# Four biases as bfloat16 parts in a 128-row tile, in place of 2-row float32r matmuls

**Profiler page.** One profiled execution on the slowest core, in us unless ns is written; L12 is line 12 of the kernel. 1 busy time (PEld: TensorE's weight loads), 2 busy tenths in 40 slices (PEclk: granted clock), 3 DMA queues, 4 the chain that ended last, 5 costly groups with the idle time before them and its releaser, 6 DMA issues.

```text
span 2438.0 us, 53401 instructions
## 1 busy us (share of the span) xinstructions
PE 2295.3 (94%) x16218; PEld 2117.9 (87%) x16218; DVE 1713.8 (70%) x5479; ACT 1483.9 (61%) x4831; POOL 382.5 (16%) x556
## 2 busy tenths in 40 slices
PE   6899999999999999999999999999999999999985
PEld 5788988988988988988988988988988988988985
DVE  5577777677777677777677777677777677777663
ACT  4556665556665556665556765556765556765551
POOL 0011111111111111111111111111111111111111
PEclk8899999999999999999999999999999999999997
DMA  5111222211222211222211222211222211222100
GB/s 167 46 37 39 62 62 62 46 42 37 62 62 62 46 42 37 62 62 62 46 42 36 62 62 62 46 42 36 62 62 62 47 42 36 62 62 62 38 19 14
DMA packets 132682, 128.45 MB, mean 53 GB/s; under 512 B 22052, under 2 KB 132648, under 8 KB 132648
## 3 DMA queue, kind: packets, MB, share of 16 engines
q1 hardware_dynamic: 132648, 128.03, 21.3%
HBM read 39.86 MB, written 12.58 MB: 22 GB/s over the span
## 4 chain that ended last, share of the span: by engine, by line
PE 82%; DVE 8%; ACT 4%; issue 4%; SPq 1%; POOL 1%; DVEq 0%; DMA 0%; ACTq 0%; POOLq 0%
PE bank L421 11%; PE bank L436 9%; PE bank L422 9%; PE bank L423 9%; PE bank L431 8%; PE bank L432 8%; PE bank L552 5%; PE bank L531 4%; PE bank L440 4%; PE bank L548 4%; PE bank L549 3%; PE bank L516 3%; DVE stat_b L990 1%; PE bank L591 1%; PE bank L648 1%
## 5 line engine op out<-in xcount | busy, mean ns | idle before, releaser
L717 ACT ACTIVATE prob<-prob,nmax 128x256 f32<-128x256 f32 x768 | 380.0, 497 | 0.0
L888 DVE CUSTOM_DVE_ANT_0 prob<-bank,adj_in 128x256 f32<-128x256 f32 x768 | 279.2, 420 | 52.6 <-PE bank L531 38.7
L431 PE MATMUL bank<-h_hi,w_hi 128*128 128x256 f32 x1152 | 296.8, 286 | 16.6 <-ACT h_hi L753 15.0
L712 ACT ACTIVATE junk<-prob 128x256 bf16<-128x256 f32 x768 | 309.7, 407 | 4.5 <-DVE nmax L888 2.8
L1072 POOL TENSOR_TENSOR ex<-ex,adjT 128x256 f32<-128x256 f32 x128 | 93.1, 749 | 1311.3 <-ACT ex L792 1311.3
L432 PE MATMUL bank<-h_hi,w_lo 128*128 128x256 f32 x1152 | 290.0, 281 | 0.0
L775 ACT ACTIVATE m_hi<-bank 128x512 fp32r<-128x512 f32 x192 | 113.8, 593 | 264.0 <-PE bank L436 264.0
L911 DVE TENSOR_TENSOR qk_part<-bank,qk_part 128x512 fp32r<-128x512 f32 x384 | 246.5, 683 | 32.2 <-ACT qk_part L728 28.6
L728 ACT ACTIVATE qk_part<-bank 128x512 fp32r<-128x512 f32 x384 | 206.3, 589 | 102.8 <-PE bank L531 101.6
L905 DVE TENSOR_SCALAR prob<-prob,rsum 128x256 f32<-128x256 f32 x768 | 251.0, 390 | 6.8
L431 PEld LDWEIGHTS bank<-h_hi,w_hi 128*128 128x128 f32 x1152 | 217.9, 189 | 24.4 <-ACT h_hi L753 21.1
(11 more groups left out here) (128 smaller groups left out, 6087.8 us busy)
## 6 DMA issues: line engine op xcount, KB each, us to landing
stack<-qk_part SPq DMA_DIRECT2D x1152, 64.0 KB, 2.0
xin<-in_x_dram SPq DMA_DIRECT2D x32, 384.0 KB, 3.8
x<-in_x_dram SPq DMA_DIRECT2D x32, 384.0 KB, 3.5
out_dram<-cz SPq DMA_DIRECT2D x32, 384.0 KB, 2.6
adj_in<-in_adj_dram SPq DMA_DIRECT2D x32, 256.0 KB, 2.7
prob<-in_L_gnn_Wq_dram SPq DMA_DIRECT2D x3, 192.0 KB, 2.5
prob<-in_L_gnn_Wk_dram SPq DMA_DIRECT2D x3, 192.0 KB, 3.7
prob<-in_L_gnn_Wv_dram SPq DMA_DIRECT2D x3, 192.0 KB, 4.3
```

Source lines behind the costliest of these rows:

```text
L431: pe.matmul(o, lh, rh, start=k == 0, stop=False)
L712: act.activation(junk[:, n, :], prob[:, g % 2, h % 2, n, :], ACT.Abs, accum_out=asum[:, h, n:n + 1]).then_inc(s_abs, 1)
L717: act.activation(p, p, ACT.Exp, bias=nmax[:, h, n:n + 1], scale=-1.0, accum_out=esum[:, h, n:n + 1]).then_inc(s_exp, 1)
L888: dve.tensor_tensor_reduce(prob[:, g % 2, i, n, :], bank[h % 2][:, n * N:(n + 1) * N], adj_in[:, n, :], -2.0, 3.0e38, ALU.add, ALU.min, nm ...
```

**Starting point.**

| what | before |
|---|---|
| time, median of 3 (lowest to highest) | 2436.58 us (2435.46 to 2438.55) |
| the profiled execution: its span | 2438.0 us |
| TensorE (PE) busy | 2295.3 us, 94% |
| VectorE (DVE) busy | 1713.8 us, 70% |
| ScalarE (ACT) busy | 1483.9 us, 61% |
| GpSimd (POOL) busy | 382.5 us, 16% |
| share of the chain that ended last | PE 82%, DVE 8%, ACT 4%, issue 4% |
| 1000 to 1076 us, one steady turn: PE, DVE, ACT busy | 73.36, 55.08, 47.55 us |
| granted TensorE clock in that stretch | 1.00 |

**Computes.**

```python
def _L0_gnn_ref(x, spatial_encoding, edge_encoding, Wq, Wk, Wv, bv, Wo, bo):
    ...
    v = (x @ Wv.T + bv).reshape(b, n, NUM_HEADS, HEAD)
    bias = (spatial_encoding + edge_encoding)[:, None]
    scores = jnp.einsum('bqhd,bkhd->bhqk', q, k) * scale + bias
    row_nonzero = jnp.any(scores != 0, axis=-1, keepdims=True)
    scores = jnp.where(row_nonzero, scores, -jnp.inf)
    p = jax.nn.softmax(scores, axis=-1)
    p = jnp.nan_to_num(p)
    out = jnp.einsum('bhqk,bkhd->bqhd', p, v).reshape(b, n, h)
    return out @ Wo.T + bo
...
    for l in range(L):
        ...
        h_lin = jnp.einsum('bsh,oh->bso', h, W_lin[l]) + b_lin[l]
        ctx = jnp.matmul(attention, h_lin)
        h = jax.nn.relu(_layer_norm(ctx, ln_a[l], ln_b[l]))
...
x = _layernorm(x + _L0_gnn_ref(x, adj, adj, ...))
x = _layernorm(x + _L1_gnn_ref(x, adj, ...))
```

**Patch.** The biases are cut into three bfloat16 parts each and laid in 12 rows of a 128-row tile whose other rows are zero. A bfloat16 tile of zeros and ones has one column for each bias, with ones in the rows that hold that bias's parts; this column, repeated 128 times, is the stationary operand. The tile `junk`, which takes the unused output of the Abs activation, goes from two halves to one, and the wait in front of each Abs with it.

```diff
+        PARTS = 3
+        bias_rows = sb("bias_rows", [P, H], BF16)
+        bias_pick = sb("bias_pick", [P, len(BIAS)], BF16)
...
-        junk = sb("junk", [P, NT, N], mybir.dt.bfloat16)
+        junk = sb("junk", [P, N], BF16)
...
-            sp.wait_ge(s_blo, len(BIAS))
-            for n in range(len(BIAS)):
-                for part, row in ((bias_hi, SR), (bias_lo, SR + 1)):
-                    sp.dma_start(r32(stack[row:row + 1, 0, 2 * n:2 * n + 2, :].rearrange("p a b -> p (a b)")[:, 0:H]),
-                                 r32(part[n])).then_inc(s_brow, 16)
+            sp.wait_ge(s_zero, 5)
+            for k in range(PARTS):
+                sp.wait_ge(s_bpart, k + 1)
+                sp.dma_start(bias_rows[k * NB:(k + 1) * NB, :], bias_part[:, k, :]).then_inc(s_brow, 16)
...
             def bias(o, n, start):
-                return pe.matmul(o, stack[SR:SR + 2, 1, 0, 0:P],
-                                 stack[SR:SR + 2, 0, 2 * n:2 * n + 2, :].rearrange("p a b -> p (a b)")[:, 0:H],
-                                 start=start, stop=False)
+                return pe.matmul(o, bias_pick[:, n:n + 1].broadcast_to([P, P]), bias_rows[:, :], start=start, stop=False)
...
-                                if k >= 2:
-                                    act.wait_ge(s_abs, at(ta, 2 * HEADS, k - 1))
+                                if k >= 1:
+                                    act.wait_ge(s_abs, at(ta, 2 * HEADS, k))
                                 elif not first_a:
-                                    act.wait_ge(s_abs, at(ta - 1, 2 * HEADS, 2 * HEADS + k - 1))
-
-                                act.activation(junk[:, n, :], prob[:, g % 2, h % 2, n, :], ACT.Abs,
+                                    act.wait_ge(s_abs, at(ta - 1, 2 * HEADS, 2 * HEADS))
+
+                                act.activation(junk[:, :], prob[:, g % 2, h % 2, n, :], ACT.Abs,
                                                accum_out=asum[:, h, n:n + 1]).then_inc(s_abs, 1)
...
-            dve.memset(r32(stack[SR:P, 1, 0, 0:P]), 1.0).then_inc(s_zero, 1)
-            dve.wait_ge(s_bias, 16 * len(BIAS))
-            for n in range(len(BIAS)):
-                dve.tensor_copy(bias_hi[n], bias_raw[n]).then_inc(s_bhi, 1)
-            dve.wait_ge(s_bhi, len(BIAS))
-            for n in range(len(BIAS)):
-                dve.tensor_tensor(bias_lo[n], bias_raw[n], r32(bias_hi[n]), ALU.subtract).then_inc(s_blo, 1)
+            dve.memset(bias_rows[:, :], 0.0).then_inc(s_zero, 1)
+            dve.wait_ge(s_bias, 16 * NB)
+            left = bias_raw
+            for k in range(PARTS):
+                dve.tensor_copy(bias_part[:, k, :], left).then_inc(s_bpart, 1)
+                if k + 1 < PARTS:
+                    dve.wait_ge(s_bpart, k + 1)
+                    dve.tensor_tensor(bias_rest[k], left, bias_part[:, k, :], ALU.subtract).then_inc(s_brest, 1)
+                    dve.wait_ge(s_brest, k + 1)
+                    left = bias_rest[k]
...
+            pool.memset(bias_pick[:, :], 0.0).then_inc(s_pick, 1)
+            for k in range(PARTS):
+                pool.wait_ge(s_pick, k + 1)
+                pool.affine_select(out=bias_pick[:, :], in_=bias_pick[:, :], compare_op=ALU.not_equal, fill=1.0,
+                                   base=-k * NB, pattern=[[-1, NB]], channel_multiplier=1).then_inc(s_pick, 1)
```

More of the change, by code:

```diff
@@ L8 @@
 F32R = mybir.dt.float32r
+BF16 = mybir.dt.bfloat16
 ALU = mybir.AluOpType
@@ L116, in r32 @@
             return ap.bitcast(F32)
[L119 to L124, removed]
+        NB = len(BIAS)
+        bias_raw = cz[0:NB, 0, :]
+        bias_rest = [um[0:NB, 0, :], um[0:NB, 1, :]]
+        bias_part = mask[0:NB, :, :].rearrange("p a b -> p (a b)").bitcast(BF16).rearrange(
+            "p (k h) -> p k h", h=H)[:, 0:PARTS, :]
         wstage = prob[:, :, :, :, :].rearrange("p a b c d -> p (a b c d)")
@@ L148, in adj_resnorm_kernel @@
         s_bias = sem("bias_landed")
-        s_bhi = sem("bias_hi")
-        s_blo = sem("bias_lo")
+        s_bpart = sem("bias_part_cut")
+        s_brest = sem("bias_rest_left")
+        s_pick = sem("bias_pick_made")
         s_brow = sem("bias_rows_placed")
@@ L365, in _ @@
                     for n, b in enumerate(BIAS):
-                        sp.dma_start(bias_raw[n], b.rearrange("(a h) -> a h", a=1)).then_inc(s_bias, 16)
+                        sp.dma_start(bias_raw[n:n + 1, :], b.rearrange("(a h) -> a h", a=1)).then_inc(s_bias, 16)
                     sp.dma_start(a_col[:, :], ln_a[0, :].rearrange("(c p) -> p c", p=P),
@@ L498, in body @@
                         if first_a:
-                            pe.wait_ge(s_brow, 16 * 2 * len(BIAS))
+                            pe.wait_ge(s_brow, 16 * PARTS)
+                            pe.wait_ge(s_pick, 1 + PARTS)
                             pe.wait_ge(s_zero, 5)
```

**Effect.** The kernel now needs 2.7% less time.

| what | before | after |
|---|---|---|
| median of 4 runs each (lowest to highest) | 2437.11 us (2435.46 to 2438.55) | 2370.87 us (2366.81 to 2372.62) |
| ratio after to before, 95% interval | | 0.9725 (0.9711 to 0.9739) |
| span of the profiled execution | 2438.0 us | 2369.9 us |
| TensorE busy, and the rest of the span | 2295.3 + 142.7 us | 2205.5 + 164.4 us |
| idle of ScalarE in front of the Abs | 4.5 us | 37.9 us |

The kernel became 2.7% faster, 66 us. It is inside the predicted range (2336 to 2398) and 13 us above the predicted 2358.

The account below looks back on a forecast made before the run. The prediction took TensorE to bound the kernel: 2436.6 us, less 95 for the bias matmuls, plus 17 given back, makes 2358 us, range 2336 to 2398.

Parts of the forecast that it names:

- The size of the gain: At the 256 bias matmuls on TensorE: each costs 0.37 us more than an ordinary one, so 95 us at most.
- a bfloat16 matmul among float32r ones needs no break: At the bias: a 128-row bfloat16 matmul of 384 columns should stream like its neighbours, with no break on either side.
- The strongest way to a slower kernel: Type changes around the bias break the stream as before; half of ScalarE's 2.4 us reaches TensorE, 38 us, 2475 us; slower 0.03.
- what was given back: On TensorE and ScalarE: 15 to 20 us of the 95 lost to earlier-met waits and the single junk tile together.
- TensorE meeting its existing waits sooner: A 4% faster TensorE sooner meets waits, mostly for VectorE's low parts before late PV products, 12.0 us in 1,000 us.
- the later wait of the Abs: On ScalarE, each Abs waits for the one just before: 0.1, perhaps 0.2 us, up to 2.4 us for each element.
- The setup: Before the main work: five small transfers fewer and one wait more, worth nothing that counts against 2,400 us.

**Why the prediction was right, and its time 13 us too low.**

**The main cause: the old bias matmul broke TensorE's stream because it used few rows.** The kernel became 66 us faster (2437.11 to 2370.87): the new bias matmul alone is worth about 95 us, and the single Abs half takes about 27 back. A bias matmul over 12 or 64 rows between matmuls over 128 rows costs the stream 0.28 us more than one over 65 or 128. With the bias cut to 64 rows, bfloat16, the kernel took 2430.25 us; with 65 rows 2370.84 us. With 12 rows it took 2427.19 us. The old 2-row float32r form cost 0.10 us more, 0.38 us in all, 256 times, or 97 us. The Trainium skill, TensorEngine Tiling (Array Packing), Key Properties, says that changing the tiling mode drains TensorE, and under When to Use Tiling it names row tiling for a contraction of 64 or less. The step between 64 and 65 rows agrees with both. With 64 rows the starts are 0.27 us apart in front of the small matmul, 0.27 behind it and 0.27 behind the first product, where neighbours have 0.18. That this is a drain is argued from the step and not shown apart.

**The size of the gain was right.** The prediction read 0.37 us for each bias from the distances between starts and expected 95 us at most. With the new bias and the Abs left as it was, the kernel took 2344.74 us against 2439.52, a gain of 94.8 us. Reading starts mattered: the length of the old bias matmul, 437 ns, exceeds the 334 to 340 ns of an ordinary one by only 0.10 us, and leaves out what it did to both of its neighbours.

**That a bfloat16 matmul among float32r ones needs no break was right, but the type was not what helped.** In float32r over 128 rows, with the biases left out of the result, the kernel took 2365.55 us, and with bfloat16 over 12 rows 2427.19. The strongest way to a slower kernel, a break at every change of type, didn't happen.

**The step that failed is what was given back.** The prediction took 15 to 20 us for two causes together, TensorE meeting its existing waits sooner and the later wait of the Abs. It is the term that was mis-sized: 17 us in the sum, some 27 measured. The first cause by itself is worth nothing that was measured: with the new bias and the Abs left alone, TensorE's waits for VectorE were 29.3 and 10.5 us, as before the change (29.1 and 10.5). That a TensorE with less work also hands its results over sooner, so that VectorE starts sooner, would explain it; no run tests that. The second was undersized. The delay on ScalarE was read well, 0.19 us for each pair, 73 us in all, where up to 2.4 us an element, or 77, was named. But it was discounted because ScalarE is idle a third of the time. Of the 73 us, 27 reached the end: (0.9725 - 0.9616) x 2439.5. With the old bias, the same edit alone cost 17 us (2456.84 against 2439.52). ScalarE's idle share says nothing of whether the Abs stands on the way from the scores to the next matmul: Abs, exponential, VectorE's normalisation and the low part of the linear layer follow one another. The two causes also work together, which the prediction didn't separate: TensorE's wait for that low part stays at 10.5 us when only the bias or only the Abs is changed, and rises to 22.3 us with both.

**The setup** was given no weight. No run tests it alone, but there is little room for it: the new bias with its setup and the old Abs gained 94.8 us, where the starts at the biases give 97.

What stays open: whether the later Abs wait has a part in the 6 us that the kernel with the old bias and the single half lost in its first 150 us, where the granted clock was lower; whether the break around a narrow matmul is the drain of a mode change; and whether the 0.10 us of the old float32r form is its unhidden weight load (0.18 us against 0.09).

**What to carry to other kernels.**

Where a small matmul stands in a stream of full ones, measure the distance between the starts around it. If it uses 64 rows or fewer, try it over 65 or more with zero rows: in this kernel, with 384-column matmuls, the step from 64 to 65 rows was worth 59 us of 2430, and over 128 rows bfloat16 and float32r were equally fast. Bound the gain by the starts before, and then look for waits that the faster stream will meet: of 73 us at the starts 59 arrived. And when a scratch tile is shrunk to pay for such a change, look for the wait that comes with it. Narrowing the type instead (two 8-bit halves in place of one 16-bit half) kept the tile as small and won 27 us back.

**What the runs showed of the hardware that was not expected.**

- The cost of a narrow matmul is the same for 12 and for 64 rows (0.81 us for three around it) and vanishes at 65 (0.52 us).
- The 96-row score matmuls go without a break: the scores' first start comes 0.18 us behind the 386-column matmul before it, as between such matmuls themselves, and the next matmul starts 0.48 us behind the first of the four, 0.12 us for each. The PE timeline of the kernel before:

```profile
1005.00 0.34 PE L649 MATMUL bank<-l_lo,m_hi 128*128 128x386 f32 x1
1005.18 0.34 PE L652 MATMUL bank<-l_hi,m_lo 128*128 128x386 f32 x1
1005.36 0.64 PE L516 MATMUL bank<-stack 96*128 96x256 f32 x4
1005.84 0.28 PE L548 MATMUL bank<-qk_part,v_hi 128*128 128x256 f32 x1
```

- A wait of ScalarE for its own Abs with accumulator output just before it costs 0.19 us, although both run on one engine in program order: the next Abs then starts 0.09 us after the accumulator read has ended, instead of 0.10 us before.
- With a repeated single column as the stationary operand, a bfloat16 weight load took 96 ns and a float32r one 188 ns, and neither slowed the stream where all 128 rows were used.
